# Attention kernel: the PV products of two neighbouring units set side by side in TensorE's order

## The edit

TensorE's order is now written for two units at a time. The first PV of each two (even unit `n`) moves from its place behind the second score group of unit `n + 1` and the max pair there, to a place behind both score groups of unit `n + 2` and the next max pair, directly ahead of the PV of unit `n + 1`. Scores, fills and max pairs keep their order among each other. On ScalarE the copy of the transposed negative maxima (`neg_out`) moves from the eighth unit to the ninth, behind its first exponential. Two small jobs of the last trip's third step are bound to other places of the loop. The semaphores, tiles and the number of banks stay.

```diff
-FILL = {0: ("qk", 0), 2: ("qk", 1), 4: ("qk", 2), 6: ("qk", 3), 7: ("neg",), 8: ("v", 0), 10: ("v", 1)}
+FILL = {0: ("qk", 0), 2: ("qk", 1), 4: ("qk", 2), 6: ("qk", 3), 8: ("v", 0), 10: ("v", 1)}
+NEG_FILL, NEG_EMPTY = 7, 9
...
             def step(trip, u, last):
                 plan = Plan(u, last)
-                for n in range(NU):
-                    todo = maxes_of(n, plan.near, plan.far)
-
-                    def scores(pair):
-                        if n < NU - 1:
-                            score_part(trip, u, n + 1, pair)
+                for n in range(0, NU, 2):
+                    todo = maxes_of(n, plan.near, plan.far) + maxes_of(n + 1, plan.near, plan.far)
+
+                    def scores(m, pair):
+                        if m < NU:
+                            score_part(trip, u, m, pair)
                         elif plan.neg:
                             score_part(trip, (u + 1) % STEPS, 0, pair)
...
-                    scores(0)
-                    if n % 2:
-                        maxes()
+                    scores(n + 1, 0)
                     fill(trip, u, n, plan, 0)
                     fill(trip, u, n, plan, 1)
-                    scores(1)
-                    if n % 2 == 0:
-                        maxes()
+                    scores(n + 1, 1)
+                    maxes()
+                    scores(n + 2, 0)
+                    maxes()
+                    scores(n + 2, 1)
                     pv_part(trip, u, n)
+                    pv_part(trip, u, n + 1)
                     maxes()
-                    fill(trip, u, n, plan, 2)
+                    fill(trip, u, n + 1, plan, 2)
...
                         act.activation(buf[:, 2 * pair:2 * pair + 2, 0:w], stp[i % 2][:, :, 0:w], ACT.Exp,
                                        scale=exp_scale[:, 0:1]).then_inc(s_exp, 1)
+                        if pair == 0 and n == NEG_EMPTY and plan.neg:
+                            neg_out(trip)
                         if pair == 0:
                             empty(trip, u, n, plan)
```

More of the change, by code:

```diff
@@ L873, in fill @@
                     v_part(trip, (u // 2 + 1) % 2, 4 * (u % 2) + 2 * at[0], part, 2)
-                if what == "neg" and plan.neg and part == 2:
+                if n == NEG_FILL and plan.neg and part == 2:
                     neg_part(trip)
@@ L906, in step @@
                         in_row(1, 2)
-                    if last and u == 2 and n == HALF_U + 1:
+                    if last and u == 2 and n == HALF_U + 2:
                         on_all(1, 2)
@@ L1060, in empty @@
                     qk_out(trip, u + 3, at[0] * QUARTER, QUARTER)
-                if what == "neg" and plan.neg:
-                    neg_out(trip)
                 if what == "v" and plan.v:
```

## The computation

```python
xn = _layernorm(x, axis=-1, eps=1e-05)
qkv = xn @ w_attn + b_attn                      # q, k, v: 32 heads x 16
scores = jnp.einsum('bqhd,bkhd->bhqk', q, k) * SCALE
scores = jnp.where(causal, scores + slopes * rel, -jnp.inf)
attn = jax.nn.softmax(scores, axis=-1)
s = jnp.einsum('bhqk,bkhd->bqhd', attn, v).reshape(B, S, HIDDEN) @ w_proj + b_proj
g = _silu(_L0_ffn_ref(xn, ...))                 # linear layer and LoRA
return x + s * g
```

## Baseline

| what | value |
|---|---|
| time, median of three runs | 750.01 us (748.48 to 750.8) |
| the profiled execution: its time, its span | 748.37 us, 746.5 us |
| TensorE matmuls busy | 657.0 us (88%) |
| VectorE busy | 546.6 us (73%) |
| ScalarE busy | 434.2 us (58%) |
| row maxima on VectorE (L1285), 576 | 371.9 us, 686 ns each |
| exponentials on ScalarE (L1077), 384 | 328.3 us, 897 ns each |
| PV on TensorE (L788) | 166.4 us, idle before it 5.5 us |

### Its profile

How to read it: one execution, slowest core, us unless ns; L and a number is a source line. 1 busy time by engine, 2 the same in 40 slices (tenths; PEclk the granted TensorE clock), 3 DMA queues, 4 the chain that set the end, 5 groups by cost and what they waited for, 6 DMA issues and landing times.

```text
span 746.5 us, 17556 instructions
## 1 busy us (share of the span) xinstructions
PE 657.0 (88%) x7385; PEld 328.2 (44%) x7385; DVE 546.6 (73%) x919; ACT 434.2 (58%) x582; POOL 118.5 (16%) x112
## 2 busy tenths in 40 slices
PE   2579999998999999999989999999999978783796
PEld 1256633334545455454545445454545424221243
DVE  6978066645767877778778787777878788775778
ACT  4662211117777867778686787768677666692000
POOL 2665000001010200102020010102000000032300
PEclk9799999999999999999999999999999999897699
DMA  9931311220111010110201111120110111265195
GB/s 280 285 102 43 84 58 43 103 84 23 46 31 54 24 54 33 51 47 31 67 9 54 39 46 46 31 68 11 53 37 34 54 70 48 74 122 134 41 355 206
DMA packets 48181, 57.43 MB, mean 77 GB/s; under 512 B 17504, under 2 KB 24360, under 8 KB 48104
## 3 DMA queue, kind: packets, MB, share of 16 engines
q1 hardware_dynamic: 45800, 52.12, 22.8%
q10 hardware_dynamic: 2304, 4.20, 1.5%
HBM read 29.09 MB, written 9.11 MB: 51 GB/s over the span
## 4 chain that ended last, share of the span: by engine, by line
PE 62%; DVE 16%; DMA 8%; SPq 7%; issue 4%; ACT 3%; ACTq 0%; DVEq 0%
PE accp L788 15%; PE fillp L727 10%; PE fillp L689 9%; PE stp L764 7%; DVE tops L1285 7%; PE stp L847 6%; PE fillp L704 6%; DMA sc<-inv_d 4%; PE fillp L738 2%; DMA bqk<-b_qk 2%; PE stp L850 2%; PE stp L772 2%; PE stp L827 1%; SPq L404 1%; DVE att L1409 1%
## 5 line engine op out<-in xcount | busy, mean ns | idle before, releaser
L1285 DVE TENSOR_REDUCE tops<-fillp 128x4 f32<-128x512 f32 x576 | 371.9, 686 | 145.2 <-PE fillp L727 101.5
L1077 ACT ACTIVATE probs<-stp,exp_scale 128x1024 f32<-128x1024 f32 (+3 forms) x384 | 328.3, 897 | 65.1 <-PE stp L772 44.4
L788 PE MATMUL accp<-probs,va 128*32 128x512 f32 (+3 forms) x1536 | 166.4, 505 | 5.5 <-DVE raw L1321 5.5
L764 PE MATMUL stp<-qks 53*128 53x512 f16 (+3 forms) x768 | 129.5, 333 | 15.9 <-ACT probs L1077 15.2
L727 PE MATMUL fillp<-qks 51*128 51x512 f16 (+3 forms) x832 | 120.6, 316 | 9.2 <-DVE tops L1285 8.4
L689 PE MATMUL fillp<-xs,wqks 128*128 128x256 f16 (+1 forms) x696 | 99.5, 295 | 5.3 <-POOL wqks L1469 5.3
L764 PEld LDWEIGHTS stp<-qks 53*128 53x128 f16 x768 | 37.9, 93 | 108.3 <-ACT probs L1077 55.0
L689 PEld LDWEIGHTS fillp<-xs,wqks 128*128 128x128 f16 x696 | 65.7, 101 | 32.1 <-issue 13.4
L727 PEld LDWEIGHTS fillp<-qks 51*128 51x128 f16 x832 | 42.4, 93 | 76.4 <-DVE tops L1285 63.7
L772 PE MATMUL stp<-maskb,identb 64*128 64x64 bf16 (+1 forms) x1024 | 64.5, 202 | 0.0
L981 ACT ACTIVATE qk<-fillp,bqk,qk_back 128x256 f32<-128x256 f32 (+1 forms) x58 | 34.0, 586 | 42.1 <-PE fillp L689 29.0
(11 more groups left out here) (140 smaller groups left out, 489.1 us busy)
## 6 DMA issues: line engine op xcount, KB each, us to landing
qks<-pieces SPq DMA_DIRECT2D x192, 64.0 KB
probs<-in_L_attn_hidden_states SPq DMA_DIRECT2D x5, 1024.0 KB, 10.4
g_d<-probs ACTq DMA_DIRECT2D x16, 256.0 KB, 2.0
att<-raw SPq DMA_DIRECT2D x32, 128.0 KB
sc<-inv_d SPq DMA_DIRECT2D x8, 512.0 KB
out<-probs SPq DMA_DIRECT2D x12, 256.0 KB, 3.5
wqk<-w_qk SPq DMA_DIRECT2D x8, 256.0 KB, 2.8
va<-g_d SPq DMA_DIRECT2D x2, 1024.0 KB, 18.6
```

The source lines that it names most:

```text
L764: m = pe.matmul(stp[pairs.n % 2][:, j, 0:w], k_of(u, j, ROWS_ALL, pair, kb * P, (kb + 1) * P), q_of(u, j, ROWS_ALL, pair, (c + 1) * CH - w ...
L788: m = pe.matmul(accp[VC * h:VC * (h + 1), CH - w:CH], va[b][:, kb, g * HG + h, :], probs[(exps.n // 2 - 1) % 3][:, h, 0:w], start=(kb == 0 ...
L1077: act.activation(buf[:, 2 * pair:2 * pair + 2, 0:w], stp[i % 2][:, :, 0:w], ACT.Exp, scale=exp_scale[:, 0:1]).then_inc(s_exp, 1)
L1285: dve.tensor_reduce(tops[:, at:at + CT], bank[:, :].rearrange("p (s n) -> p s n", n=P), AX.X, ALU.max)\
```

## Measured

The kernel now needs 5.4% more time.

The changed kernel takes 790.13 us (785.62 to 793.06, four runs) against 749.71 us for the kernel before (748.48 to 750.8): the ratio is 1.0545, with a 95% interval of 1.05 to 1.0591. It is slower by about 40 us. The granted TensorE clock is about the same over the span (0.962 before, 0.96 after) and over the first 13 of the 16 steps (0.99 and 0.98).

What follows compares the result with a forecast made beforehand. TensorE was taken to set the pace in the sixteen attention steps. 4 wide rounds x 14 steps x 0.5 us is 28 us; with at most 5.5 us back and a few us for the copy, 24 us: 774 us (757 to 788).

Steps and rivals of the forecast that it cites:

- The main cause: Wide rounds: the moved PV had covered the waits for VectorE's bank and ScalarE's exponential; TensorE then stands about 0.7 us.
- Two waits: Around the second max pair: VectorE frees its first bank near 412.96, ScalarE's exponential ends at 413.35; one PV covered both.
- the sum: Whole kernel: 28 us from wide rounds, less what comes back, plus the later copy's cost, makes 24 us slower.
- what comes back: Where the accumulator's copy out was waited for: at most 5.5 us returns, by the page's PV row.
- The rounds: Attention steps: 0.5 us lost in each of four wide rounds, nothing in narrow ones, over 14 steps: 28 us.
- The last steps: Only 14 of the 16 steps, those with all max pairs, were counted as losing time.
- The later copy of the negative maxima: Copy moved to the ninth unit: costs at most a few us, in transfers that start later.
- The way to the other side: PV restarts, about 0.25 us a round, come back in all 96 rounds, VectorE catches up: about 730 us; faster 0.13.

## Afterwards

### Why the prediction was right in its direction and too small in its size

**The main cause** is the one that was forecast. (A PV is TensorE's product of the exponentials and the values, a max pair two blocks of scores of which VectorE takes the row maxima; a round is the work for two units, with three max pairs and one fill of q, k or v for a later step.) The moved PV had filled the time in which VectorE works on the first max pair. With the PV order changed alone the kernel took 782.97 us against 748.68 us, 34 of the 40 us; with the PV put one place ahead of the second max pair, and all else as changed, it took 753.16 us; with it directly behind that pair, 802.18 us. TensorE works in program order, so the second max pair, standing for its bank, holds back both PVs and all that follows: in the round of units 4 and 5 the pair stood until 1.25 us behind the first one, and the PVs started 0.67 us behind it. TensorE's idle time ahead of the max pairs rose from 9.2 to 61.1 us.

**Two waits stand side by side**, as the prediction read them off the kernel before (VectorE's bank free near 412.96, the exponential over at 413.35). With the row maxima cut to a quarter the round of units 4 and 5 fell only from 6.02 to 5.92 us, as the scores behind then waited for the exponential; with the exponentials halved alone it stayed at 6.02 us; with both it fell to 5.62 us, against 5.43 us in the kernel before. Both waits are shown for this round. In the rounds of units 6 and 8 shorter maxima alone gave back 0.42 and 0.37 us.

**The step that failed is the sum, 28 us less what comes back, to 24 us.** Four of its terms were off:

- The rounds. "0.5 us in a wide round, nothing in narrow ones", over 14 steps, gave 28 us. The four rounds of a step with 512-wide units lost 0.61, 0.59, 0.50 and 0.60 us and the two narrow ones 0.08 and 0.16 us: 2.54 us a step, 33 us in the 13 steps with all fills. The single round that was worked out from rows held (0.59 against 0.5 us); that narrow rounds lose nothing did not.
- The last steps. The sum has one of the last three steps as a step like the others and nothing for the last two. In the profiled executions the three took 98.6 us instead of 85.0 us, and 98.1 us with the PV order changed alone. ScalarE, which was busy for 19.8 of the 20.9 us of the last step, now stands for scores that come behind two PVs, and the granted clock was 0.90, 0.86 and 0.87 in the three steps against 0.95, 0.89 and 1.00. With the PV ahead of the second max pair they took 86.3 us. How much of this the clock is stays open.
- The later copy of the negative maxima, "at most a few us". The changed kernel took 790.13 us, and with the copy put back 782.97 us: 7 us. The copy's transfers go out ahead of those of the q and k pieces in one queue, the last of these now lands later, and ScalarE waits up to 2.05 us for it before it takes the first fill of the next step. That fill's bank is what the second max pair needs, and TensorE stood there too. Before, ScalarE waited up to 1.03 us, but a PV stood ahead of that max pair, and the first rounds stayed at 5.08 to 5.10 us from the second step on. With the copy put back, all first rounds but the first step's are 5.68 or 5.69 us; as changed they run from 5.69 to 8.20 us.
- What comes back, "at most 5.5 us" where the PV had waited for the accumulator to be copied out. That idle time did fall, from 5.5 to 0.6 us, but no round became shorter. What came back lay elsewhere: the second and third rounds, some of which wait for the next weights, exceeded their shortest lengths by 10.6 us in sum before and by 7.8 us after.

Against the 24 us forecast stand 40 us in the medians. The spans of the profiled executions differ by 44.7 us: 36.9 us in the first 13 steps, 13.6 us in the last three, and 5.8 us less ahead of and behind them.

**The way to the other side**, that restarts of PV blocks come back whole and VectorE catches up, came true in its first half only. (96 rounds at 0.25 us are 24 us, which would have given 726 us rather than about 730 us.) With the even unit's PV directly behind the second max pair, so that the two PVs stand apart again, each round was longer by 0.24 us than with the two side by side: a restart comes back in each round. Of this 0.14 us lies behind the PVs, as two side by side take 1.86 us and two single ones 1.00 us each. The Trainium skill, "TensorEngine Tiling (Array Packing)", Key Properties, states that changing the tiling mode drains TensorE. The trace agrees that a place where PV and scores meet costs something, with these 0.24 us. Against them stands the wait for VectorE's bank: from the scores ahead of the second max pair to that pair 1.03 us pass instead of 0.23 us. VectorE did not catch up; its idle time ahead of the row maxima rose from 145.2 to 186.2 us.

### What to carry to other kernels

Work that an in-order engine does between handing a buffer to another engine and needing it back is cover, and its place is worth its length: before moving it, write down each wait that ends in its shadow, and when. Where several waits end there together, the one that a profile names is only the last; taking it away gives back the distance to the next. A small move on another engine is to be followed through the queue that it feeds, since what stands behind it there is late too.

### What the runs showed that was not expected

The undisturbed lengths of the rounds repeat within 0.02 us from step to step, so lost time can be counted by round and kind. The first rounds were irregular in most of the kernels with the later copy: 5.41 to 6.31 us with the PV ahead of the second max pair, 6.0 to 8.7 us (from the second step on) with both the row maxima and the exponentials shortened, where the rounds between are shorter. With the PV directly behind the second max pair they stayed at 5.92 or 5.93 us (from the second step on) although the copy stood late, so the later place alone does not make them irregular. SyncE's queue needed 8.47 us to issue the 12 transfers of the pieces in the step shown, some 0.7 us each.
